# Layer 2's fp4 rounding of the inner values: comparisons written as bf16 tiles and added by TensorE

**Trace summary.** How to read it: one execution, slowest core, us unless ns; L and a number is a source line. 1 busy time by engine, 2 the same in 40 slices (tenths; PEclk the granted TensorE clock), 3 DMA queues, 4 the chain that set the end, 5 groups by cost and what they waited for, 6 DMA issues and landing times. The chain is left out here.

```text
span 685.7 us, 6790 instructions; the slowest of 8 cores (679.0 to 685.7 us)
## 1 busy us (share of the span) xinstructions
PE 562.9 (82%) x1745; PEld 264.0 (38%) x1756; DVE 499.5 (73%) x989; ACT 336.0 (49%) x709; POOL 274.6 (40%) x263
## 2 busy tenths in 40 slices
PE   4878788888979877789999989994878887878766
PEld 2335343334444433344444434332462233333322
DVE  3898796667767975447777452967747879998996
ACT  1436688564567985322231213552306865744530
POOL 0462244425944554000000001430011589997994
PEclk9998697789985989859999997997767779998998
DMA  8940002221232123130221000000030234362230
GB/s 244 350 168 0 1 13 43 54 47 31 40 63 46 39 48 70 55 124 0 94 89 49 0 0 1 0 0 1 0 122 2 64 61 123 64 129 54 66 57 15
DMA packets 43270, 41.64 MB, mean 61 GB/s; under 512 B 35776, under 2 KB 36032, under 8 KB 42592
## 3 DMA queue, kind: packets, MB, share of 16 engines
q1 hardware_dynamic: 43232, 41.21, 22.8%
HBM read 32.48 MB, written 0.33 MB: 48 GB/s over the span
## 5 line engine op out<-in xcount | busy, mean ns | idle before, releaser
L2168 DVE TENSOR_TENSOR_SCAN s_ss_st<-s_ss_da,s_banks 128x512 f32<-128x512 f32 x64 | 74.6, 1208 | 1.1
L541 POOL TENSOR_SCALAR s_exps<-s_exps,s_inv 128x512 bf16<-128x512 bf16 x64 | 45.2, 714 | 61.9 <-DVE s_inv L611 61.9
L853 POOL TENSOR_TENSOR s_loc_work<-s_loc_work,s_loc_tot 128x384 f32<-128x384 f32 x32 | 27.9, 873 | 49.6 <-DVE s_loc_tot L987 49.6
L594 DVE TENSOR_SCALAR_CACHE_REDUCE s_scores<-s_att_s 128x512 bf16<-128x512 f32 x64 | 43.5, 680 | 5.7 <-PE s_att_s L486 5.6
L2211 POOL TENSOR_TENSOR s_ss_hc<-s_ss_st,s_ss_cs 128x512 f32<-128x512 f32 x32 | 40.5, 1266 | 12.4 <-DVE s_ss_st L2168 9.7
L2314 PE MATMUL s_banks<-s_hid,s_experts 128*128 128x512 f32 x64 | 33.8, 655 | 12.7 <-DVE s_norm_cen L2379 12.7
L268 POOL TENSOR_TENSOR s_sc_n_rstd<-s_sc_n_var,held_pack 128x4 f32<-128x4 f32 x3 | 3.0, 1007 | 101.6 <-DVE s_sc_n_var L262 101.6
L517 ACT ACTIVATE s_exps<-s_scores 128x512 bf16<-128x512 bf16 x64 | 39.8, 622 | 6.7 <-DVE s_scores L597 6.5
L1387 DVE TENSOR_TENSOR s_hid<-s_gate,s_u_ps 128x512 f32<-128x512 f32 x32 | 22.0, 686 | 25.1 <-PE s_u_ps L1306 22.2
L527 ACT ACTIVATE s_junk_act<-s_exps 128x512 bf16<-128x512 bf16 x64 | 39.5, 618 | 0.1
L2216 POOL TENSOR_TENSOR s_ss_hc<-s_ss_st,s_ss_cs 128x512 f32<-128x512 f32 x31 | 39.4, 1270 | 0.0
(11 more groups left out here) (453 smaller groups left out, 1358.6 us busy)
## 6 DMA issues: line engine op xcount, KB each, us to landing
s_ss_cs<-held_c SPq DMA_DIRECT2D x32, 256.0 KB, 4.1
s_experts<-in_moe SPq DMA_DIRECT2D x8, 768.0 KB, 4.2
held_pack<-in_pack SPq DMA_DIRECT2D x1, 4947.5 KB, 39.9
s_experts<-in_moe SPq DMA_DIRECT2D x8, 512.0 KB, 6.7
held_pack_early<-in_pack_early SPq DMA_DIRECT2D x1, 3050.0 KB, 26.1
held_pack_early<-in_pack_early SPq DMA_DIRECT2D x1, 1357.0 KB, 9.2
held_packb<-in_packb SPq DMA_DIRECT2D x1, 1320.2 KB, 13.8
held_pack_early<-in_pack_early SPq DMA_DIRECT2D x1, 1024.0 KB, 17.3
```

The source lines that it names most:

```text
L541: pool.tensor_scalar(row, row, self.stat(self.inv, u), 1.0, ALU.mult, ALU.mult).then_inc(self.scaled, 1)
L594: dve.tensor_scalar(row, self.s_ps[u % 2][:, :], 1.0, MASKED, ALU.mult, ALU.max, accum_out=top).then_inc(self.s_copied, 1)
L2168: dve.tensor_tensor_scan(self.st[:, r, c, way], self.da[:, u % self.DEEP, c, way], self.dbu[:, c, way], 0.0, ALU.mult, ALU.add).then_inc(s ...
```

**Old kernel.**

| what | before |
|---|---|
| time, median of 3 runs | 686.5 us |
| the profiled execution: time / span of its slowest core | 687.48 us / 685.7 us |
| busy in the span: TensorE, VectorE, ScalarE, GpSimd | 562.9, 499.5, 336.0, 274.6 us |
| layer 2, first to last instruction | about 412 to 498 us |
| granted clock of TensorE, 440 to 466 us | 1.00, busy 24.59 of 26 us |
| granted clock of TensorE, 470 to 498 us | 0.70, busy 17.22 of 28 us |
| VectorE and ScalarE busy, 470 to 498 us | 23.28 and 7.77 of 28 us |

**Task.**

```python
def _L2_attn_ref(x, ...):                    # memory part
    ...
    y = y @ Wproj.T
    yn = _rms_norm(y)
    mlp = jnp.square(jnp.maximum(yn @ Wfc.T, 0.0)) @ Wcp.T
    return y + mlp

def _L2_ffn_ref(x, w_gate, w_up, w_down):    # fp4 part
    BLOCK = 16
    _GRID = jnp.array([0.0, 0.5, 1.0, 1.5, 2.0, 3.0, 4.0, 6.0])
    _MID = jnp.array([0.25, 0.75, 1.25, 1.75, 2.5, 3.5, 5.0])
    def fp4_quant_dequant(x):
        xb = x.reshape(shape[:-1] + (shape[-1] // BLOCK, BLOCK))
        scale = jnp.max(jnp.abs(xb), axis=-1, keepdims=True) / 6.0
        scale = jnp.maximum(scale, jnp.float32(1e-12))
        xn = xb / scale
        idx = jnp.searchsorted(_MID, jnp.abs(xn))
        q = _GRID[idx] * jnp.sign(xn) * scale
        return q.reshape(shape)
    def fp4_linear(x, w):
        return jnp.einsum('bsk,nk->bsn', fp4_quant_dequant(x), fp4_quant_dequant(w))
    h = jax.nn.silu(fp4_linear(x, w_gate)) * fp4_linear(x, w_up)
    return fp4_linear(h, w_down)
```

**Change tried.** The comparisons of the inner values are written as separate bf16 tiles: in the first half 4 by VectorE and 3 by ScalarE (Sign, then Relu), in the second 7 by VectorE. TensorE multiplies the 7 tiles of each of the four 352-column pieces by an identity and adds them up in PSUM, and VectorE multiplies the halves by the sum. Neighbouring comparisons no longer wait for each other. Scaling back goes ahead of the count. The memory part's norm is moved some steps forward relative to the fp4 part on each engine, and its two projections get more, smaller steps. COSTS are changed, so that both parts now have equal sums.

```diff
@@ GatedMemory
-    COSTS = [1] * (ST + 3) + [2] * 6
+    COSTS = [1] * (ST + 3) + [2] * 7
@@ tensor
         yield
-        yield from self.norm.tensor(pe)
+        self.norm.tensor_var(pe)
+        yield
+        self.norm.tensor_spread(pe)
+        yield
         pe.wait_ge(self.norm.ready, self.norm.parts)
         for n in range(NF):
...
+            if n % 2:
+                yield
@@ vector
-        dve.wait_ge(self.y_out, 1)
-        yield
-        yield from self.norm.vector(dve)
+        yield
+        self.norm.vector_var(dve)
+        yield
+        yield
+        self.norm.vector_scale(dve)
+        yield
+        yield
         done(dve.tensor_tensor(k.x[:, :], k.x[:, :], self.y[:, :], ALU.add))
@@ Fp4Mlp
-    COSTS = [1] * (1 + FP4_STEPS + NT) + [1.0] * (2 * FP4_STEPS + 1)
+    COSTS = [1] * (1 + FP4_STEPS + NT) + [2] * 7
+    STEP_UP = (0.5, 0.5, 0.5, 0.5, 1.0, 1.0, 2.0)
+    BY_DVE, BY_ACT = ((3, 4, 5, 6), (0, 1, 2, 3, 4, 5, 6)), ((0, 1, 2), ())
@@ tensor
-        for _ in range(2 * FP4_STEPS):
-            yield
+        for _ in range(3):
+            yield
+        self.tensor_count(pe, 0)
+        yield
+        self.tensor_count(pe, 1)
+        yield
         pe.wait_ge(self.h_quant, 2)
...
+    def tensor_count(self, pe, i):
...
+        pe.wait_ge(self.dve_levels, sum(len(n) for n in self.BY_DVE[:i + 1]))
+        pe.wait_ge(self.act_levels, sum(len(n) for n in self.BY_ACT[:i + 1]))
+        for m in range(2):
+            for n in range(len(FP4_MID)):
+                ins = pe.matmul(self.pair[:, m, 0:I2], self.identb[:, :], self.levels[:, i, n, m * I2:(m + 1) * I2],
+                                start=(n == 0), stop=(n == len(FP4_MID) - 1))
+        ins.then_inc(self.count_in, 1)
@@ scalar
+    def scalar_levels(self, act, i):
...
+            act.activation(self.side[:, :], self.a[:, i, :], ACT.Sign, bias=self.mids[:, n:n + 1]).then_inc(self.side_out, 1)
+            act.wait_ge(self.side_out, e + 1)
+            act.activation(self.levels[:, i, n, :], self.side[:, :], ACT.Relu, scale=self.STEP_UP[n]).then_inc(self.act_levels, 1)
@@ vector
+    def vector_levels(self, dve, i):
...
+            dve.tensor_scalar(self.levels[:, i, n, :], self.a[:, i, :], FP4_MID[n], self.STEP_UP[n],
+                              ALU.is_gt, ALU.mult).then_inc(self.dve_levels, 1)
...
+    def multiply(self, dve, i):
+        dve.wait_ge(self.count_in, i + 1)
+        both = self.ht[:, 2 * i:2 * i + 2, :]
+        dve.tensor_tensor(both, both, self.pair[:, :, 0:I2], ALU.mult).then_inc(self.h_quant, 1)
...
-        for i in range(2):
-            yield from fp4(done, self.half(i), self.a[:, i, :], self.c[:, :], self.sc, 2 * I2 // QB,
-                           (self.abs_ready, 2 * i + 4), self.h_quant)
-            dve.wait_ge(self.h_quant, i + 1)
+        self.block_scales(dve, done, 0)
+        self.scale_in(dve, 0)
+        yield
+        self.vector_levels(dve, 0)
+        yield
+        self.block_scales(dve, done, 1)
+        yield
+        self.scale_in(dve, 1)
+        self.scale_out(dve, done, 0)
+        self.vector_levels(dve, 1)
+        yield
+        self.multiply(dve, 0)
+        self.scale_out(dve, done, 1)
+        yield
+        self.multiply(dve, 1)
+        yield
```

More of the change, by code:

```diff
@@ L1667, in scalar @@
         act.activation(self.y[:, :], self.y_ps, ACT.Copy).then_inc(self.y_out, 1)
+        self.norm.scalar_square(act)
         yield
-        yield from self.norm.scalar(act)
+        yield
+        yield
         for n in range(NF):
+            if n % 2 == 0 and n:
+                yield
             act.wait_ge(self.h_in, n + 1)
@@ L1686, in gpsimd @@
         yield
-        yield from self.norm.gpsimd(pool)
+        self.norm.gpsimd_power(pool)
+        yield
+        for _ in range(5):
+            yield
     def vector(self, dve):
@@ L1725, with __init__ @@
 class Fp4Mlp:
-    COSTS = [1] * (1 + FP4_STEPS + NT) + [1.0] * (2 * FP4_STEPS + 1)
-    def __init__(self, k, s, banks):
+    COSTS = [1] * (1 + FP4_STEPS + NT) + [2] * 7
+    STEP_UP = (0.5, 0.5, 0.5, 0.5, 1.0, 1.0, 2.0)
+    BY_DVE, BY_ACT = ((3, 4, 5, 6), (0, 1, 2, 3, 4, 5, 6)), ((0, 1, 2), ())
+    def __init__(self, k, s, bank, pair):
         self.k = k
-        sb = lambda n, sh: s.sb(f"f4_{n}", sh)
-        self.t_ps, self.g_ps, self.u_ps = banks
+        sb = lambda n, sh, dt=F32: s.sb(f"f4_{n}", sh, dt)
+        self.t_ps, self.g_ps, self.u_ps, self.pair = bank, pair[:, 0, :], pair[:, 1, :], pair
+        self.levels, self.side = sb("levels", [P, 2, len(FP4_MID), 2 * I2], BF16), sb("side", [P, 2 * I2], BF16)
+        self.identb, self.mids = sb("identb", [P, P], BF16), sb("mids", [P, len(FP4_MID)])
+        (self.consts, self.in_scale, self.dve_levels, self.side_out, self.act_levels, self.count_in) = (
+            s.sem(f"f4_{n}") for n in ("consts", "in_scale", "dve_levels", "side_out", "act_levels", "count_in"))
         self.xt, self.xq = sb("xt", [P, NT * P]), sb("xq", [P, T])
@@ L1741, in __init__ @@
         self.gate = sb("gate", [P, 2, I2])
-        self.a, self.c = sb("a", [P, 2, 2 * I2]), sb("c", [P, 2 * I2])
+        self.a, self.c = sb("a", [P, 2, 2 * I2]), sb("c", [P, T])
         self.abs_ready = s.sem("f4_abs_ready")
-        self.sc = sb("sc", [P, 2, 2 * I2 // QB])
+        self.sc = sb("sc", [P, 2, 2, 2 * I2 // QB])
         (self.xt_in, self.x_quant, self.xq_in, self.xq_out, self.g_in, self.u_in, self.gate_out, self.ht_out,
@@ L1768, in tensor @@
             yield
-        for _ in range(2 * FP4_STEPS):
+        for _ in range(3):
             yield
+        self.tensor_count(pe, 0)
+        yield
+        self.tensor_count(pe, 1)
+        yield
         pe.wait_ge(self.h_quant, 2)
-        pe.wait_ge(self.gate_out, NT)
         for n, (lo, m) in enumerate(I2_CUTS):
@@ L1782, in tensor @@
         yield
+    def tensor_count(self, pe, i):
+        if i:
+            pe.wait_ge(self.h_quant, i)
+        else:
+            pe.wait_ge(self.gate_out, NT)
+            pe.wait_ge(self.ht_out, NT)
+            pe.wait_ge(self.consts, 2)
+        pe.wait_ge(self.dve_levels, sum(len(n) for n in self.BY_DVE[:i + 1]))
[5 more added lines that the diff above has]
+        ins.then_inc(self.count_in, 1)
     def half(self, i):
@@ L1811, in scalar @@
         self.magnitudes(act, 1)
-        for _ in range(2 * FP4_STEPS):
+        yield
+        for i in range(2):
+            self.scalar_levels(act, i)
+            yield
+        for _ in range(3):
             yield
@@ L1817, in scalar @@
         yield
+    def scalar_levels(self, act, i):
+        act.wait_ge(self.consts, 2)
+        act.wait_ge(self.in_scale, i + 1)
+        for j, n in enumerate(self.BY_ACT[i]):
+            e = len(self.BY_ACT[0]) * i + j
+            if e:
+                act.wait_ge(self.act_levels, e)
+            act.activation(self.side[:, :], self.a[:, i, :], ACT.Sign, bias=self.mids[:, n:n + 1]).then_inc(self.side_out, 1)
+            act.wait_ge(self.side_out, e + 1)
+            act.activation(self.levels[:, i, n, :], self.side[:, :], ACT.Relu, scale=self.STEP_UP[n]).then_inc(self.act_levels, 1)
@@ new lines, in gpsimd, with block_scales @@
+    def gpsimd(self, pool):
+        for n in self.BY_ACT[0]:
+            ins = pool.memset(self.mids[:, n:n + 1], -FP4_MID[n])
+        ins.then_inc(self.consts, 1)
+        pool.tensor_copy(self.identb[:, :], self.k.w("ident")).then_inc(self.consts, 1)
+        for _ in range(1 + FP4_STEPS + NT + 1):
+            yield
+        for _ in range(6):
+            yield
+    def block_scales(self, dve, done, i):
+        a = self.a[:, i, :].rearrange("p (n q) -> p n q", q=QB)
+        scale, inv = self.sc[:, i, 0, :], self.sc[:, i, 1, :]
+        dve.wait_ge(self.abs_ready, 2 * i + 4)
+        done(dve.tensor_reduce(scale, a, AX_X, ALU.max))
+        done(dve.tensor_scalar(scale, scale, 1.0 / 6.0, 1e-12, ALU.mult, ALU.max))
+        done(dve.reciprocal(inv, scale))
@@ new lines, in scale_in @@
+    def scale_in(self, dve, i):
+        a = self.a[:, i, :].rearrange("p (n q) -> p n q", q=QB)
+        dve.tensor_tensor(a, a, self.sc[:, i, 1, :].unsqueeze(2).broadcast_to([P, 2 * I2 // QB, QB]),
+                          ALU.mult).then_inc(self.in_scale, 1)
+    def vector_levels(self, dve, i):
+        dve.wait_ge(self.in_scale, i + 1)
+        for n in self.BY_DVE[i]:
+            dve.tensor_scalar(self.levels[:, i, n, :], self.a[:, i, :], FP4_MID[n], self.STEP_UP[n],
+                              ALU.is_gt, ALU.mult).then_inc(self.dve_levels, 1)
@@ L1819, in vector, with scale_out @@
+    def scale_out(self, dve, done, i):
+        h = self.half(i).rearrange("p (n q) -> p n q", q=QB)
+        done(dve.tensor_tensor(h, h, self.sc[:, i, 0, :].unsqueeze(2).broadcast_to([P, 2 * I2 // QB, QB]), ALU.mult))
+    def multiply(self, dve, i):
+        dve.wait_ge(self.count_in, i + 1)
+        both = self.ht[:, 2 * i:2 * i + 2, :]
+        dve.tensor_tensor(both, both, self.pair[:, :, 0:I2], ALU.mult).then_inc(self.h_quant, 1)
```

(9 more changed lines are left out.)

**Estimate beforehand.** VectorE bounds layer 2's tail before, TensorE's queue after: stage end near 495.3, 2.1 us earlier, or near 493 if the clock stays near 1.00. Gain put at 3.5 us: 683.0 us, range 679.3 to 687.0.

**After the run.** The edit saved 0.57% of the run time.

The kernel after took 683.94 us (median of 22 runs), the kernel before 687.21 us in the same number. The medians hold the seven executions of the 44 that took over 696 us, in which cores of a die ran at a lower granted clock; the ratio, 0.9943 with a 95% interval of 0.9931 to 0.9956, leaves such executions out. That is 3.9 us less, faster by just over half a per cent.

A forecast was written before the change was run, and what follows sets the result against it.

The forecast's parts named there:

- VectorE's saving of 7 to 8 us: Tail of layer 2: eleven plain comparisons, 5.8 us, replace 13.0 us of comparisons and doublings; VectorE alone ends 7 to 8 us earlier.
- ScalarE's six passes: Tail of layer 2: six passes over 704 columns, about 0.8 us each, fit into ScalarE's idle 14 us.
- The path changes to TensorE: Tail of layer 2: products 4.8 to 5.7, counts 6.3, products behind 3.6 us, to about 491; stage ends near 495.3.
- The first large products: Memory part on TensorE: with the norm ahead, the 7.89 us wait mostly vanishes; they start near 476 instead of 483.81 us.
- The counts: TensorE, tail of layer 2: 28 bf16 products of 352 columns, about 0.22 us each, 6.3 us in all.
- The forecast end without help from the clock: End of layer 2's stage: near 495.3 us instead of 497.39, 2.1 us earlier.
- The clock may stay near 1.00 once the stretch is filled: Tail of layer 2: granted clock, 0.70 before, may stay near 1.00, taking another 2 us or so; end near 493.
- The flipped order in the eleven steps ahead: Eleven steps ahead of the tail: the two parts' order flips as costs are equal; counted as nothing, within 1 us.
- The way to the slower side: TensorE's queue: counts ahead of the memory part's products, 28 x 0.4 = 11 us; stage 3 us later, 689.5 us; slower 0.08.

**Why the prediction was nearly right, and which of its steps were off.**

The forecast was 3.5 us less (683.0 us); the kernel is 3.9 us faster (ratio 0.9943, 0.9931 to 0.9956). The path was right; that the sum came so near was in part luck, as two of its terms were off in opposite directions.

**The main cause, and it is shown.** Before, VectorE's chain of comparisons ended last in the tail of layer 2: TensorE's transpositions waited for VectorE's last product, 4.3 us before the stage's last addition. The change takes 8.4 us off VectorE there (24.45 us busy before, 16.03 after, from the last product of gate and up to the stage's last addition), gives TensorE 4.7 to 5.2 us of counts (the 28 products that add up the comparisons), and moves TensorE's first large products 7 us forward (64.9 us behind the stage's start, 71.7 before); the tail then ends when TensorE's queue is through, 4.1 us earlier (30.06 us before, 26.01 after). Both pieces are needed. With the norm's new order alone, the comparisons left on VectorE, the ratio was 1.0008; with the counts alone and the old order it was 1.0064, slower than before; together it is 0.9943. Both trials also kept the fp4 part first in the eleven steps ahead, and neither gained by it. That TensorE sets the end afterwards was shown by leaving 24 of the 28 count products out: they had taken 3.6 us, and the stage shrank by another 3.6 us.

**VectorE's saving of 7 to 8 us: right in kind, slightly short.** The forecast priced eleven comparisons at 0.53 us. One takes 0.52 us, but four in a row took 1.82 and seven 3.14 us, 0.45 each, so neighbours overlap; in the chain before, where each waited for the one ahead of it, one took 0.53 us with a gap behind it. The eleven took 4.96 us, not 5.8, and VectorE saved 8.4 us. Against a comparison that also adds, 0.91 us in the chain, that is a factor of two. The Trainium skill, "VectorE: DVE Perf Modes", section "The perf-mode tier table", gives tensor_scalar on fp32 data in SBUF a mode of twice the base rate, and tensor_tensor on fp32 only the base rate. The trace agrees in kind: over 704 columns of fp32 a tensor_scalar took 0.53 us and a tensor_tensor 0.89 us, a factor of 1.7 with whatever is fixed in each.

**ScalarE's six passes (three comparisons of the first half, two passes each) fit into its idle time: right, for the order after the change.** They took 0.79 to 0.88 us each and ended 1.2 us before ScalarE had its next input. In the old order of the norm they held up its squares: moving only those squares ahead of the passes took the stage from 88.1 to 85.5 us.

**The path changes to TensorE: right.** The first large products were forecast near 476 us, 63.9 us behind the stage's start on the core of before; on the slowest core of after they came 64.9 us behind it, since that core reached the tail after 57.3 us and not 56.0 us. The counts were forecast at 6.3 us, from bf16 products of another shape. They took 2.98 and 2.25 us, 5.2 in all, on the slowest core, and 4.7 us on one of the five cores, of eight, that agree with each other: 1.1 to 1.6 us less. The second count ran at the full clock, 0.16 us for one product. The projections around the first count took 5.66 us, forecast 4.8 to 5.7. The forecast end without help from the clock, 2.1 us earlier, was too late by about 1 us: the tail was 4.1 us shorter, the stretch ahead of it 0.8 us longer, the stage 3.3 us shorter.

**The clock may stay near 1.00 once the stretch is filled: the step that failed.** The forecast took 1.4 us of its 3.5 from this: VectorE's comparisons and the last count would then be the limit. On the slowest core the granted clock was 0.50 from 473 to 479.5 us, because TensorE still idled for 2.4 and 1.9 us ahead of the norm's short products (2.4, 0.8 and, behind them, 1.4 us on the five cores that agree). With five products added that fill this idle time and are used by nothing, the clock did stay at 1.00, and the stage was 2.2 us shorter on the three cores that reached the tail when the five of after do, so the price was well judged and the condition wasn't met. Nor did that gain reach the end on those three cores: the unchanged code behind took 2.2 us longer, at a lower clock. On four other cores it did reach the end, but the time goes by the slowest core, and the whole was at 0.994 (0.9917 to 0.9963) again. The Trainium skill, "TensorE: Matmul & The Clock Gate", section "What's actually happening", says that the default state is the throttled one and activity releases it; the trace agrees, with 0.50 after the idle stretch in both kernels and 1.00 up to the start of the down projection when it is filled.

**The flipped order in the eleven steps ahead counts as nothing: off by about 1 us in the stage, right for the whole.** In these steps, the memory part's recurrence and the fp4 part's first rounding, the memory part goes first on each engine once the costs are equal. That stretch took 56.72 us for 55.95; with the fp4 part put first again by its costs alone it took 55.90 us, and the gap to the next layer 0.90 us for 1.26. The stage, gap included, was 0.95 us shorter, but the unchanged code behind it took as much longer, and from the stage's start to the end both kernels took 270.1 to 270.3 us on the cores that agree. So the luck lies elsewhere: the 1.4 us hoped for from the clock did not come, and the counts were 1.1 to 1.6 us cheaper than the forecast had them.

**The way to the slower side: not taken, but near.** It priced 28 products at 0.4 us, 11 us at the low clock, standing in front of the projections; no row had the 0.4. At the low clock 14 of them took 4.27 us, 0.31 each. In the order of the change the first count stands between the projections, and only a part of it ran at the low clock. In the old order the first count stood ahead of the spread and both ahead of the projections, and that kernel was 0.64% slower; 2.6 us of its stage came from the norm's squares behind ScalarE's passes, which this way did not count on.

**What stays open.** Of the 3.9 us, the stage explains 2.9. The medians of the part behind it differ by 0.4 us, less than its cores do, and the remaining half microsecond isn't attributed either; one profiled execution of each kernel can't settle it. Nor is it known why some cores get the full clock a few microseconds earlier at the start of the stage (55.1 us to the tail instead of 56.7), or why the unchanged code behind took anything from 186.1 to 188.8 us on the cores of one execution.

**What to carry to other kernels.**

When a chain on one engine is spread over three, look at what stands behind it in each of the three queues. Short steps of a second, dependent chain (here a norm: square, variance, power, spread, scale) had to go ahead of the new long ones here; the same offloading made this kernel 0.6% slower with them behind, and 0.6% faster with them ahead. And test both halves of such a change alone: neither of these was a gain by itself. When a gain comes from the clock or from a shift of under a microsecond, compare the time to the end of the program too, and not the stage alone.

**What the runs showed of the hardware that was not expected.**

- A gain from TensorE's clock inside a stage can be lost behind it: filled with otherwise useless products, the tail ran at a granted clock of 1.00 and was 2.2 us shorter, and the same three cores then took 188.3 to 188.5 us for unchanged code that took 186.1 to 186.3 us, with 0.63 instead of 0.69 granted in its first 60 us. On four other cores of the same execution the gain was kept.
- A gain from the order of two independent parts was lost too: with the fp4 part first in the eleven steps the stage and its gap were 0.95 us shorter, and the time from the stage's start to the end stayed at 270.1 to 270.3 us. The 3.6 us of count products left out were not given back (266.6 us).
- Independent comparisons of 704 columns overlap on VectorE: 0.52 us for one, 3.14 us for seven in a row.
- The bf16 products of 352 columns with an identity took 2.25 us for 14 at a granted clock of 1.00 (0.16 each) and 4.27 us at the low level (0.31 each).
